# Scattering the experts' weighed rows by token, in a transformer block with a mixture of experts

### What does this kernel compute?

```python
h = _layernorm(x) * (1 + ca) + sa
x = x + ga * attention(h, ...)
h = _layernorm(x) * (1 + cb) + sb
logits = jnp.einsum('btd,ed->bte', h, router_w)
top_vals, top_idx = jax.lax.top_k(logits, 2)
top_w = jax.nn.softmax(top_vals, axis=-1)
y = einsum(square(relu(einsum(h, w1))), w2)          # for every expert
x = x + gb * sum over the two chosen experts of top_w * y
```

### What does the change do?

- `experts`: the tile's rows carry three more numbers, written in `route`: 2 x token + 1, the first choice, and the difference of the two logits (row width 259 instead of 256). After each tile's turn ACT takes an Exp of the difference; DVE works out from it the softmax weight of the row and its destination, 2 x token + choice; the copy of `e_yps` becomes a multiplication by the weight; POOL scatters the tile's rows by token into `y_pairs` in place of SP's store by tile. Rows of padding get a destination out of bounds and are dropped.
- The last part loads whole blocks of pairs (512 tokens x 2 rows, 1 MB, three buffers), adds the two rows, multiplies by the gate and adds the residual.
- `route`: the residual stays in SBUF (`x1s`); residual and choices are not stored to DRAM; the zero rows are written here, while the tables are made. Loops over the 4 batches are unrolled, as is DVE's loop over the 18 rounds.
- A tile's buffer is free for the next load after `weigh`, not after the turn.

```diff
--- before.py
+++ after.py
@@ route, sync @@
             def body(it, more, more_o):
                 if more:
                     sp.wait_ge(S["x_added"], 2 * it + 2)
                     load_x(it + 1)
-                for r in range(2):
-                    store(it, r, S["h2_ready"], flat(x1[r]), g["x1d"], x1_kept)
-                if more:
+                    sp.wait_ge(S["h2_ready"], 2 * it + 2)
                     rows(it + 1)
...
+            sp.wait_ge(S["z_ready"], 1)
+            sp.dma_start(g["xg"][NEXP * CAP:NEXP * CAP + P, :], zrows[:]).then_inc(S["z_stored"], 16)
+            sp.wait_ge(S["tail_ready"], 1)
+            for n in range(NEXP):
+                tail = sp.value_load(g["tail"][0:1, n:n + 1], min_val=n * CAP, max_val=n * CAP + B * T)
+                sp.dma_start(g["xg"][bass.ds(tail, P), :], zrows[:]).then_inc(S["z_stored"], 16)
             sp.wait_ge(S["tables_ready"], 1)
...
@@ route, gpsimd @@
-            with pool.Fori(0, B) as it:
+            for it in range(B):
+                for r in range(2):
+                    pool.iota(tok[:], [[2 * P, TT]], base=2 * (it * T + r * BLK) + 1, channel_multiplier=2).then_inc(S["g_step"], 1)
...
+                    pool.tensor_copy(h2[r][:, :, E:E + 1].rearrange("p t o -> p (t o)"), tok[:]).then_inc(S["g_step"], 1)
...
@@ route, vector @@
-                dve.tensor_copy(cho[r][:, 2], top8[:, :, 0:2].rearrange("p t k -> p k t"))
+                dve.tensor_tensor(h2[r][:, :, E + 2], top8[:, :, 1], top8[:, :, 0], ALU.subtract)
+                dve.tensor_copy(h2[r][:, :, E + 1], idx8[:, :, 0])
...
@@ experts, gpsimd @@
-            pool.wait_ge(rows_written, 1)
-            with pool.Fori(0, B) as it:
...
-                            pool.indirect_dma_start(out=yk[r][:, k, t, :], out_offset=None, in_=g["yg"],
-                                                    in_offset=bass.IndirectOffsetOnAxis(ap=pos[r][:, k * TT + t:k * TT + t + 1], axis=0)).then_inc(fetched[r], 16)
+            for it in range(ROUNDS):
+                for s in range(NX):
+                    pool.wait_ge(y_ready[s % 2], count_of(s, it) + 1 + FREE)
+                    pool.tensor_tensor(pcarry[:, s:s + 1], g["neg_half"][:, 0:1], g["neg_half"][:, 0:1], ALU.mult).then_inc(carried, 1)
+                    pool.indirect_dma_start(out=g["yg"], out_offset=bass.IndirectOffsetOnAxis(ap=dest[s][:, 0:1], axis=0),
+                                            in_=ys[s][:], in_offset=None, bounds_check=2 * TOKENS - 1, oob_is_err=False).then_inc(y_stored[s], 16)
...
@@ experts, sync @@
-                    sp.wait_ge(x_turned[s % 2], (NX // 2) * (n - 1) + (s // 2 + 1) + FREE)
+                    sp.wait_ge(weighed[s % 2], count_of(s, n - 1) + 1 + FREE)
...
-            sp.wait_ge(z_ready, 1)
-            for n in range(NEXP):
-                sp.dma_start(rows_of(g["xg"], g["tails"][n]), zrows[:]).then_inc(z_stored, 16)
...
             for s in range(NX):
-                sp.wait_ge(y_stored[s], 16 * ROUNDS + FREE)
...
+                sp.wait_ge(y_stored[s], 16 * ROUNDS)
+            for n in range(2 * B):
+                if n >= NY:
+                    sp.wait_ge(summed, n - NY + 1)
+                sp.dma_start(yk[n % NY][:].rearrange("p t k e -> p t (k e)"), pairs[n]).then_inc(pair_in[n % NY], 16)
...
@@ experts, scalar @@
                 act.activation(xT[q][:].rearrange("p c t -> p (c t)"), xps[q][:, 0:E], ACT.Copy).then_inc(xT_ready[q], 1)
+                act.activation(ratio[s][:], xt[s][:, E + 2:E + 3], ACT.Exp).then_inc(ratio_ready[q], 1)
...
-            act.wait_ge(diff_ready, 1)
-            act.activation(ediff[:], ediff[:], ACT.Exp).then_inc(exp_ready, 1)
...
@@ experts, vector @@
-            for b in range(2 * B):
-                d.done(dve.tensor_tensor(hot[:], row(g["iota"]), cho[:, b, 1, :]...is_equal))
...
+            def weigh(s, rounds):
+
+                q, n, j = s % 2, count_of(s, rounds), NX * rounds + s
+                dve.wait_ge(ratio_ready[q], n + 1)
+                st.done(dve.tensor_tensor(first[s][:], xt[s][:, E + 1:E + 2], g["expert_f"][:, j:j + 1], ALU.is_equal))
+                if rounds:
+                    dve.wait_ge(y_stored[s], 16 * rounds)
+                st.done(dve.scalar_tensor_tensor(dest[s][:], first[s][:], -1.0, xt[s][:, E:E + 1], ALU.mult, ALU.add))
+                st.done(dve.tensor_scalar(rec[:], ratio[s][:], 1.0, None, ALU.add))
+                st.done(dve.reciprocal(rec[:], rec[:]))
+                dve.scalar_tensor_tensor(wgt[s][:], ratio[s][:], first[s][:, 0:1], rec[:], ALU.max, ALU.mult).then_inc(weighed[q], 1)
...
                     relu((s + 1) % NX, it + (s + 1) // NX)
+                    weigh((s + 1) % NX, it + (s + 1) // NX)
                     dve.wait_ge(y_ps[q], n + 1 + FREE)
-                    dve.wait_ge(y_stored[s], 16 * it + FREE)
-                    dve.tensor_copy(ys[s][:], yps[q][:, 0:E]).then_inc(y_ready[q], 1)
+                    dve.wait_ge(weighed[q], n + 1 + FREE)
+                    dve.tensor_scalar(ys[s][:], yps[q][:, 0:E], wgt[s][:, 0:1], None, ALU.mult).then_inc(y_ready[q], 1)
...
+            for n in range(2 * B):
+                r = n % NY
+                dve.wait_ge(pair_in[r], 16 * (n // NY + 1))
+                st.done(dve.tensor_tensor(z[n % 2][:], yk[r][:, :, 0, :], yk[r][:, :, 1, :], ALU.add))
+                st.done(dve.tensor_tensor(z[n % 2][:], z[n % 2][:], gates[:, n // 2:n // 2 + 1, :].broadcast_to((P, TT, E)), ALU.mult))
+                if n >= NY:
+                    dve.wait_ge(stored[r], 16 * (n // NY))
+                dve.tensor_tensor(og[r][:], z[n % 2][:], g["x1s"][:, n], ALU.add).then_inc(summed, 1)
```

More of the change, by code:

```diff
@@ L35 @@
 VW = 32
+TOKENS = B * T
+XW = E + 3
 Q_PART = (0, 0, 0, 1, 1, 2)
@@ L96, in build @@
         w_loaded = sem(top, "w_loaded")
[L98 to L102, removed]
+        xg = nc.dram_tensor("x_rows", (ROWS, XW), FP32, kind="Internal").ap()
+        yg = nc.dram_tensor("y_pairs", (2 * TOKENS, E), FP32, kind="Internal").ap()
         count = sb(top, "count", [P, NEXP])
         tail = sb(top, "tail", [P, NEXP], I32)
-        close_up = sb(top, "close_up", [P, NEXP])
         iota = sb(top, "iota", [P, NEXP])
@@ L122, in build @@
         w2s = sb(top, "w2s", [P, NEXP, CH, E])
-        tails, first_rows = [], []
+        x1s = sb(top, "x1s", [P, 2 * B, TT, E])
+        first_rows = []
         route(nc, sb, pb, sem, locals())
@@ L715, in route @@
         aT = two("m_aT", [P, CE, BLK])
-        x1 = two("m_x1", [P, TT, E])
+        x1s = g["x1s"]
         stats = sb(c, "m_stats", [P, TT, 6])
@@ L723, in route @@
         pcarry = sb(c, "m_pcarry", [P, 2])
-        h2 = two("m_h2", [P, TT, E])
-        hT = two("m_hT", [P, CE, BLK])
+        h2 = two("m_h2", [P, TT, XW])
+        tok = sb(c, "m_tok", [P, TT], I32)
+        ztok = sb(c, "m_ztok", [P, 1], I32)
+        zrows = sb(c, "m_zrows", [P, XW])
+        hT = aT
         lg = sb(c, "m_lg", [P, TT, NEXP])
@@ L749, in route @@
         x_in = [sem(c, f"m_x_in{i}") for i in range(2)]
-        x1_kept = [sem(c, f"m_x1_kept{i}") for i in range(2)]
-        cho_kept = [sem(c, f"m_cho_kept{i}") for i in range(2)]
         sent = [sem(c, f"m_sent{i}") for i in range(2)]
@@ L785, in body @@
                     load_x(it + 1)
-                for r in range(2):
-                    store(it, r, S["h2_ready"], flat(x1[r]), g["x1d"], x1_kept)
-                if more:
+                    sp.wait_ge(S["h2_ready"], 2 * it + 2)
                     rows(it + 1)
-                for r in range(2):
-                    if more_o:
+                if more_o:
+                    for r in range(2):
                         sp.wait_ge(S["turned"], TT * (2 * it) + TT * (3 + r))
                         load_o(it + 2, r)
-                    store(it, r, S["pos_ready"], cho[r][:].rearrange("p a k t -> p (a k t)"), g["chod"], cho_kept)
             rows(0)
@@ L805, in _ @@
                 sp.dma_start(g["w2s"][:, n], g["w2"][n].rearrange("(c p) e -> p c e", p=P)).then_inc(g["w_loaded"], 16)
[L806 to L809, removed]
+            for it in range(B - 1):
+                body(it, True, it < B - 2)
+            sp.wait_ge(S["z_ready"], 1)
[4 more added lines that the diff above has]
+                sp.dma_start(g["xg"][bass.ds(tail, P), :], zrows[:]).then_inc(S["z_stored"], 16)
             sp.wait_ge(S["tables_ready"], 1)
-            for n in range(NEXP):
-                g["tails"].append(sp.value_load(g["tail"][0:1, n:n + 1], min_val=n * CAP, max_val=n * CAP + B * T))
             for j in range(NX):
                 g["first_rows"].append(sp.value_load(g["row_of"][0:1, j:j + 1], min_val=0, max_val=NEXP * CAP))
-            for r in range(2):
-                sp.wait_ge(x1_kept[r], 16 * B + FREE)
-                sp.wait_ge(cho_kept[r], 16 * B + FREE)
+            sp.wait_ge(S["z_stored"], 16 * (NEXP + 1))
         @block.gpsimd
         def _(pool):
```

(142 more changed lines are left out.)

38 lines of the change are left out of this document (11 added, 27 removed).

### Where does the old version spend its time?

The page is one execution under the profiler, slowest core; times in us unless marked ns, Lnnn a source line. Parts: engine busy times, 40 slices in busy tenths (PEclk is TensorE's granted clock), DMA queues, the critical chain, the costliest instruction groups (busy, mean ns, idle before and its releaser), DMA issues. The chain is left out here.

```text
span 2095.0 us, 42404 instructions
## 1 busy us (share of the span) xinstructions
PE 1734.5 (83%) x15380; PEld 745.5 (36%) x15381; DVE 1605.0 (77%) x2104; ACT 1386.3 (66%) x2579; POOL 321.7 (15%) x469
## 2 busy tenths in 40 slices
PE   4878899999999999999999999994665369999900
PEld 2541122222222222222222222224554368888800
DVE  5878799999999999999999999945787422222245
ACT  1433799999999999999999999991222134444400
POOL 3440000000000000000000000000333300000075
PEclk7985899999999999999999999997677589999955
DMA  3661311111111111111111111008542121122255
GB/s 109 228 233 44 115 49 42 42 43 42 47 48 38 46 43 46 44 40 49 43 42 43 42 47 47 13 12 278 166 168 91 61 73 63 64 63 65 65 174 169
DMA packets 132567, 164.35 MB, mean 78 GB/s; under 512 B 29108, under 2 KB 100404, under 8 KB 132408
## 3 DMA queue, kind: packets, MB, share of 16 engines
q1 hardware_dynamic: 122040, 141.23, 21.3%
q0 software_dynamic: 6144, 16.79, 2.3%
q10 hardware_dynamic: 4224, 4.19, 0.6%
HBM read 96.07 MB, written 65.27 MB: 77 GB/s over the span
## 5 line engine op out<-in xcount | busy, mean ns | idle before, releaser
L657 DVE TENSOR_REDUCE a_negmax<-a_mps 128x1 f32<-128x1024 f32 x1024 | 1175.5, 1215 | 63.0 <-PE a_mps L582 62.9
L689 ACT ACTIVATE a_p<-a_eps 128x512 f32<-128x512 f32 x2048 | 1105.0, 598 | 79.5 <-PE a_eps L602 64.5
L615 PE MATMUL a_ops<-a_p,a_v 128*32 128x256 f32 x8192 | 656.2, 392 | 19.2 <-ACT a_oT L675 19.2
L602 PE MATMUL a_eps<-a_q,a_k 51*128 51x512 bf16 x2048 | 639.0, 385 | 24.6 <-DMA a_q<-a_mparts 24.0
L582 PE MATMUL a_mps<-a_k,a_q 48*128 48x512 bf16 x2048 | 646.7, 390 | 15.2 <-PEq L268 10.1
L615 PEld LDWEIGHTS a_ops<-a_p,a_v 128*32 128x32 f32 x8192 | 163.6, 108 | 428.7 <-issue 247.6
L602 PEld LDWEIGHTS a_eps<-a_q,a_k 51*128 51x128 bf16 x2048 | 127.5, 94 | 479.8 <-ACT a_p L689 398.1
L562 POOL TENSOR_TENSOR a_mparts<-a_mrow,a_unit 16x128 bf16<-16x128 f32 x64 | 28.6, 447 | 1106.2 <-ACT a_mrow L667 1106.2
L1322 DVE TENSOR_SCALAR e_relu<-e_hps 128x512 f32<-128x512 f32 x73 | 50.5, 691 | 152.6 <-PE e_hps L1252 152.3
L1252 PE MATMUL e_hps<-e_xT,e_w 128*128 128x128 f32 x1168 | 147.6, 280 | 16.6 <-issue 16.1
L1252 PEld LDWEIGHTS e_hps<-e_xT,e_w 128*128 128x128 f32 x1168 | 138.2, 193 | 35.2 <-issue 32.8
(11 more groups left out here) (192 smaller groups left out, 1149.2 us busy)
## 6 DMA issues: line engine op xcount, KB each, us to landing
o_quads<-a_oT SPq DMA_DIRECT2D x32, 512.0 KB, 2.6
m_o<-o_quads SPq DMA_DIRECT2D x8, 2048.0 KB, 9.8
a_k<-k_parts SPq DMA_DIRECT2D x384, 32.0 KB
a_q<-q_parts SPq DMA_DIRECT2D x768, 16.0 KB
e_x<-x_rows SPq DMA_DIRECT2D x76, 128.0 KB, 2.1
y_rows<-e_y SPq DMA_DIRECT2D x72, 128.0 KB, 1.7
v_quads<-p_vaug SPq DMA_DIRECT2D x8, 1024.0 KB, 5.2
a_v<-v_quads SPq DMA_DIRECT2D x32, 256.0 KB
```

Source lines behind the costliest of these rows:

```text
L602: pe.matmul(eps[e % 3][:], ks[q % NBUF][rows, f // 2, u % ST * P:(u % ST + 1) * P], qs[q % NBUF][rows, u // ST, f // 2, :], start=True, st ...
L615: last = pe.matmul(ops[32 * f:32 * f + VW, cols], vs[q % NBUF][:, i, (f // 2) * VW:(f // 2 + 1) * VW], probs[u % NPROB][:, f, cols], start ...
L657: dve.tensor_reduce(negmax[m % 2][:, col:col + 1], mps[i % 2][:], AX.X, ALU.max, negate=True).then_inc(mtaken[i % 2], 1)
L689: act.activation(probs[w % NPROB][:, f, :], eps[e % 3][:], ACT.Exp).then_inc(edone, 1)
```

### What were the times without the change?

| what | value |
|---|---|
| median of 3 executions | 2094.15 us |
| the profiled execution: its own time / its span | 2096.8 us / 2095.0 us |
| busy share of the span: PE, DVE, ACT, POOL | 83%, 77%, 66%, 15% |
| window 1700 to 1750 us (tiles): PE, DVE, ACT busy | 45.77, 14.49, 23.00 us |
| window 2000 to 2050 us (last part): PE, DVE, POOL busy | 0, 25.14, 38.73 us |
| the same window: DMA share, GB/s moved | 0.58, 175 |
| window 1700 to 1950 us: granted PE clock | 1.00 |
| DVE 128x1024 fp32 add in the last part (`c_out`) | 1226 ns |
| DMA `v_quads<-p_vaug`, 1024 KB, issue to landing | 5.2 us |
| DMA `o_quads<-a_oT`, 512 KB, issue to landing | 2.6 us |
| last tile's `e_yps` matmuls begin | 1988.40 us |

### Did it help?

Change in run time: -3.4%.

The kernel after takes 2023.07 us (median of 4 executions, 2022.19 to 2026.71 us) beside 2094.7 us for the kernel before in the same comparison. The ratio is 0.9656, with a 95% interval of 0.9636 to 0.9676: 71.6 us less.

What follows compares the result with a forecast made beforehand. The prediction took PE to bound the tile loop, and POOL's gathers the old last part, with loads and stores left after. Sum: 2094 - 11 + 4 - 45 - 2 = 2040 us, range 2024 to 2062 us.

Steps and rivals of the forecast that it cites:

- the gathers: Last part, about 101 us: bound by POOL issuing 64 gathers, 67.6 us busy and 19.1 us between them; these go.
- the price of what takes the gathers' place: Last part: 8 MB in at 5.2 us per 1 MB, 4 MB out at 2.6 us per 0.5 MB; about 56 us, 45 off.
- The start of the expert stage: First tile loads stop waiting behind zero-row stores, second tile's relu behind DVE's sums over the choices; 11 us off.
- The tile loop: PE-busy loop over 72 tiles: new Exp on ACT delays the weights' copy, 0 to 0.1 us per tile, 4 us added.
- Routing: Routing loses residual stores and loop turns, gains small writes by POOL and DVE; 2 us off.
- The strongest way to end slower: Tile loop: Exp makes ACT reload its table twice a tile, 180 us over 72 tiles, near 2215 us; slower 0.03.

### Why was the prediction right in direction and wrong in size?

Predicted were 2040 us, 2024 to 2062. Measured were 2023.07 us, just below the range. The gain was 71.6 us where 54 had been forecast.

- **Main cause: the gathers.** The prediction said that the last part (the sum of the rows block by block, behind all tiles) was bound by POOL issuing 64 indirect gathers, about 87 us of 101, and that these go. That held. With the gathers alone put back into the changed kernel it took 2073.6 us, 50.5 us more, with a block every 10.08 us, eight gathers of 1.26 us. With them, but with DVE's 24 operations in place of 80, the last part still took 93.4 us (104.8 before, 43.1 after), so DVE's work was not its limit. And with the residual kept in SBUF as the only change to the old kernel, it stayed at 105.8 us, so bytes were not. Of the 61.7 us that the last part lost, 50.3 stand between gathers and block loads; 9.3 more come from a shorter row of gathers in that run (80.4 us from the first to the end of the last, after 89.7), for a reason that was not taken apart.
- **The step that failed: the price of what takes the gathers' place.** The prediction priced 8 loads of 1 MB at 5.2 us and 8 stores of 0.5 MB at 2.6 us. In full that is 62.4 us; it took "some 50 to 60 us", 56 with the ends, in place of 101, and so 45 us off. From its first load to the end the last part measured 39.7 us (43.1 from the last tile's result), and 61.7 us went in place of the 45. These 17 us more are most of the 19 us by which the profiled spans lie further apart than forecast. Those 5.2 and 2.6 us are times from issue to landing of transfers elsewhere in the kernel; added up they stand for 200 GB/s, as if no transfer overlapped another. With three buffers for the loads, beside the stores, the trace shows 400 GB/s as a mean from 1996 to 2014 us, and 3.9 us per block in place of 7.8. Three experiments bear this out. With one buffer, so that no load overlaps another or the sum, the same bytes moved at 145 GB/s and the kernel took 2070.9 us. With the residual's 4.19 MB put back on top, the kernel took 2033.4 us, 10.4 us more, 9.0 of them in the last part, at 405 GB/s. With five buffers the rate stayed at 398 GB/s.
- **What bounds it now.** The DMA engines' 400 GB/s, 3.93 us per block, with DVE's 3.65 us right behind. With one of DVE's three operations per block left out, the time stayed at 2022.1 us and DVE waited 1.45 us per block. With five buffers it was 2021.4 us, DVE never waited after the first block, and the pace was its own.
- **The start of the expert stage.** Forecast were 11 us off, by the stores of zero rows gone ahead of the first tile load and DVE's sums over the choices gone ahead of the second relu; measured 8.7. The first tile load did come 7.0 us earlier after the last scatter. The second half gave 1.7 us only. The forecast read the relu's wait, which was 5.5 us, but PE had other work meanwhile and stood still 1.45 us behind it. PE's wait for the first Square fell from 1.38 to 0.79 us; what is left is ACT's loading of four expert numbers, 2.4 us, ahead of that Square.
- **The tile loop.** Forecast were +4 us for the Exp ahead of the copy of the expert's weights; measured +0.9. The place was right: PE's weight loads waited 18 times for that copy, 3.2 us in all, but they run ahead of the matmuls, and no matmul's own wait is put down to the copy. A round of four tiles took 16.44 us after 16.38: the products for the hidden layer were 0.19 us longer and "issue" at the loop's turn 0.17 us shorter, which was not taken apart.
- **Routing.** Forecast were 2 us off; measured 3.8. With the residual's stores put back its last scatter came 1.5 us later, but 0.8 us of that also stood in the run that only put the gathers back. In the old kernel, the residual kept in SBUF and the loops unrolled brought that scatter 5.4 us earlier, 1.6 more than the whole change did, so an estimate from these figures is that the small writes that were added took 1.6 us back. How the 5.4 us divide between stores and loops was not taken apart.
- **The strongest way to end slower**, a table reload by each Exp, did not come: one load of 1.28 us stands ahead of the loop and none in it.

The Trainium skill, page "DMA: Bandwidth & Descriptors", section "Bandwidth", has 341 GB/s for a transfer of 1 MB and 425 GB/s for one of 16 MB, both for loads issued from GpSimd and timed by the DMA engines' busy span. This case agrees in the direction and not in the size for 1 MB. One load of 1 MB issued by SP with no other beside it, the first in the run with one buffer, let DVE start 5.15 us after its issue (204 GB/s, the latency counted in), and the stream of loads and stores ran at 400 GB/s; the measured figures decide here.

### What carries over to other kernels?

A landing time from a profile prices one transfer; for a stream with several in flight divide its bytes by the rate of a busy window, and trim the window to where the queue is never empty. Issues of an engine are cheap where that engine idles and dear where nothing else runs: 72 scatters under the matmuls cost 0.9 us together with all else that was added there, 64 gathers after them cost 50. A piece that is worth nothing beside the present limit (in the last part, the residual in SBUF) can be worth 9 us once that limit is gone, so judge the pieces of a change together. The wait of an engine in the middle of a chain is not what the chain loses: the relu's 5.5 us of waiting cost PE 1.45.

### What did the runs show of the hardware?

- One indirect DMA of 128 rows took POOL 0.954 us with 0.30 us between two, while DVE ran three large operations per block. In the old last part, with ten DVE operations per block beside them, the mean was 1.056 us, and 1.091 us in the run with the residual in SBUF. What lengthens them was not isolated.
- A load of 1 MB and a store of 0.5 MB issued at the same time kept DVE waiting 6.8 us; in the same run the first load, with no store beside it, took 5.15 us from its issue to DVE's start.
- A stream of 1 MB loads and 0.5 MB stores held 400 GB/s with three buffers for the loads and 398 with five, and 405 GB/s where a second load of 0.5 MB per block was added.
- Rows of 1036 bytes in place of 1024 made no difference that is seen in the tile loads: 2.0 us from issue to landing after, 2.1 before.
- The Trainium skill, page "DMA: Bandwidth & Descriptors", section "Issuing engines are not separate DMA queues", says that all issuers share the same 16 DMA engines. The runs fit this: stores issued by ACT's queue and loads by SP's shared the 400 GB/s, and 1.573 MB per block took 3.93 us.
